# The flag's branch is taken where each engine idles ahead of attention, and the live-tail case stands second and runs to the end

## The chip, the cores and the metric

The kernel runs on the 8 cores of one Trainium2 chip, each with its own rows of the output. The metric is the time on the device of the slowest core, in microseconds. Each core has five engines with a program of their own each: PE (TensorE, matmuls), DVE (VectorE), ACT (ScalarE), POOL (GpSimd) and SP (SyncE, which here only issues DMAs). They meet at semaphores.

## What is computed

```python
x = x + L0_xattn(layernorm(x), ctx, lens, ...)        # project x; add a decayed running sum of rows of ctx, gathered by cumsum(lens)
x = x + L0_ffn(layernorm(x), ...)                     # layernorm, quantised 256->1024, gelu, layernorm, quantised 1024->256
x = x + L1_xattn(ctx, layernorm(x), mask, b)          # attention, 8 heads of 32, keys and values from ctx
x = x + L1_ffn(layernorm(x), ...)                     # quantised 256->1024, 3-tap convolution over rows, silu, quantised 1024->256

# in L1_xattn
logits = einsum('bhqd,bhkd->bhqk', Q, K) + b[0]
logits = logits + -1e+30 * (1.0 - mask)
out = einsum('bhqk,bhkd->bhqd', softmax(logits), V)
```

x has 2048 rows of 256, ctx 1601 rows of 512. The quantised layers round activations to 8 bits by row and weights to -1, 0 or 1 by their mean. The mask of the inputs is 0 for the first 1201 or more of the 1601 keys and 1 for those behind. A key whose mask is below the largest mask gets a logit lower by 1e30, so only keys with the largest mask count. A kernel that finds the largest mask among the last four tiles of 128 keys to be above the largest of the nine tiles before can leave those nine out.

## The kernel before

Each core holds 256 rows in two tiles of 128, and a third, small tile with the two neighbouring rows (the halo) that the convolution needs. The order of work on every engine is written out by hand, and so is each wait. The stages are: the gather and its running sum (X1), the first feed-forward (X2), attention (X3), the second feed-forward with its convolution, and the output.

**The flag.** DVE reduces the mask to two maxima; PE turns them (`mcol_ps`), and DVE writes `flag` (L769), right after it has scaled the gathered rows (U, L764) and before it adds up X1 (L776) and takes its statistics (L778), tile by tile, as PE's running sum (L1201) delivers them in `out_ps`. `flag` is 1 where only the last tiles count.

**The branch.** At attention each of PE, DVE, ACT and POOL waits for the flag, loads it into a register (L301) and compares. The case of the last four tiles (`LIVE_TAIL`) stands first in the program, the case of all 13 tiles (`KT`) second, and the code behind attention after both. With these inputs the flag is 1: an engine falls into the first case and at its end jumps over the second.

**What stands around it.** On PE, the branch comes after the first two tiles' queries have been turned (L1276, L1280) and holds the scores (L1349, L1351), the turning of the weights (L1367) and the weighing of the values (L1386), unit by unit: 17 units, one for each head and tile and one for the halo. Behind it come `weighted_rows(1)` (L1294), which needs DVE's copy L942, the turning of the quantised rows (L1410, L1414), and the second feed-forward (L1433, L1426, L1441, L1446). On DVE, it holds the masking of the scores (L1061), parts of the second tile's preparation and the normalising of the result; `weight_clip(3)` (L739, L741) is its last work, and L1433 waits for it. Behind it comes `undone` (L1079), which needs PE's `h_ps`. Ahead of it stand `scaled2(HALO)` (L849, ending with L665) and the flag's load. On ACT it holds the exponentials (L587) and the copies of the turned weights (L596); behind it comes a table load for Silu (L614). On POOL the last-tiles case is empty.

**Ahead of attention.** POOL copies the keys' high parts (L363, L365) with one power (`rsqrt(5)`, L349) between them that waits for DVE's variance of X1 (L784). PE turns the keys (L1214), waiting for the flag ahead of the fourth group, and then waits for DVE's q1 (L809) to turn it (L1235). ACT copies the turned keys (L514) and then q1 (L524). SP's queue loads the third and fourth weights from 32.9 us on.

Of the kernel before, what the change touches and what calls it, by code (L numbers as in the profile page):

```python
# [81 lines left out]
def build(nc, T, out_d):  # L82
    held = ExitStack()
    with held:
# [249 lines left out]
        def _(pool):  # L334
# [29 lines left out]
            rsqrt(5, rc1[:, :], r1[:, :])  # L364
            g.tensor_copy(Khigh3, Khigh).then_inc(sem["Kcopy"], 1)  # L365

            def weight_round(i):
                pool.wait_ge(sem["wrec"], i + 1)
                g.tensor_scalar(Wst[i], Wst[i], wrec[:, i:i + 1], ROUND, ALU.mult, ALU.add).then_inc(sem["wround_last"], 1)  # L369
            weight_round(1)  # L370

            pool.wait_ge(sem["Km"], 2)
            g.tensor_tensor(Klow, heads(Krest[:, :, :]), Kmiddle, ALU.subtract).then_inc(sem["Kl"], 1)

            pool.wait_ge(ld["ld_rowf"], 48)
            for t in range(NT):
                n = N_OF[t]
                pool.wait_ge(sem["X1"], t + 1)
                g.tensor_tensor(X1b[0:n, t, :], X1[0:n, t, :], b2[0:n, :], ALU.add).then_inc(sem["X1b"], 1)

            pool.wait_ge(ld["ld_mrow"], 16)
            pool.wait_ge(ld["ld_battn"], 16)
            g.tensor_scalar(masktail[:, :], mtail_i[:, :], -1.0, -MASK_STEP, ALU.add, ALU.mult).then_inc(sem["g_step"], 1)
            pool.wait_ge(sem["g_step"], 1)
            g.tensor_scalar(masktail[:, :], masktail[:, :], battn[:, 0:1], None, ALU.subtract).then_inc(sem["maskneg"], 1)
            for t in range(TILES):
                rsqrt(6 + t, rc2[:, t:t + 1], r2[:, t:t + 1])

            rsqrt(8, rc2[0:2, HALO:NT], r2[0:2, HALO:NT])
            pool.wait_ge(sem["rstd"], 8)  # L390
            pool.wait_ge(sem["t2"], 1)
            pool.wait_ge(ld["ld_rowh"], 48)
            wh = w2[0:2, HALO % 2, :]
            g.tensor_scalar(wh, gl[0:2, HALO, :], nmean[0:2, HALO:NT], rc2[0:2, HALO:NT], ALU.add, ALU.mult).then_inc(sem["w2h"], 1)
            pool.wait_ge(sem["w2h"], 1)
            g.tensor_tensor(wh, wh, ln2_g[0:2, :], ALU.mult).then_inc(sem["w2h"], 1)
            pool.wait_ge(sem["w2h"], 2)
            g.tensor_tensor(wh, wh, ln2_b[0:2, :], ALU.add).then_inc(sem["w2h"], 1)  # L398
            rsqrt(9, rp3[:, 0:1], r3[:, 0:1])

            weight_round(2)

            pool.wait_ge(sem["sc2"], NT)
            pool.wait_ge(sem["q2"], 1)
            g.tensor_scalar(t2[0:2, HALO % 2, :], w2[0:2, HALO % 2, :], sc2[0:2, HALO:NT], ROUND, ALU.mult, ALU.add).then_inc(sem["t2"], 1)
            rsqrt(10, rp3[:, 1:2], r3[:, 1:2])
            weight_round(3)
            rsqrt(11, rp3[0:2, HALO:NT], r3[0:2, HALO:NT])

            def rest(nkt, kt0):  # L410

                if nkt == KT:
                    head = slice(0, TAIL * P)
                    pool.wait_ge(sem["w16"], 4)
                    g.dma_start(KTr[:, :, :], T["kT"].rearrange("(k p) n -> p k n", p=P)).then_inc(ld["ld_rest"], 16)
                    g.dma_start(Vrest[:, :, :], T["v"].rearrange("(t p) d -> p t d", p=P)[:, 0:TAIL, :]).then_inc(ld["ld_rest"], 16)
                    g.dma_start(mrest_i[:, :], T["mrow"][head].partition_broadcast(P)).then_inc(ld["ld_rest"], 16)
                    pool.wait_ge(ld["ld_rest"], 48)
                    pool.wait_ge(sem["X2"], NT)
                    g.tensor_copy(maskneg[:, TAIL * P:], masktail[:, :]).then_inc(sem["rest_mask"], 1)  # L420
                    g.tensor_scalar(maskneg[:, head], mrest_i[:, :], -1.0, -MASK_STEP, ALU.add, ALU.mult).then_inc(sem["g_step"], 1)
                    pool.wait_ge(sem["g_step"], 2)
                    g.tensor_scalar(maskneg[:, head], maskneg[:, head], battn[:, 0:1], None, ALU.subtract).then_inc(sem["rest_mask"], 1)
            attention(pool, rest)
            rsqrt(12, rc4[:, 0:1], r4[:, 0:1])
            rsqrt(13, rc4[:, 1:NT], r4[:, 1:NT])

            pool.wait_ge(ld["ld_conv"], 32)
            for p in range(HK // 2):
                c = 2 * p  # L430
                pool.wait_ge(sem["hh"], c + 1)
                if p >= 2:
                    pool.wait_ge(sem["cv2_even"], p - 1)
                g.tensor_tensor(tap[:, p % 2, :], hh[:, c, 2:2 + ROWS], convw[:, c, 2:3].broadcast_to([P, ROWS]), ALU.mult).then_inc(sem["tap"], 1)
                pool.wait_ge(sem["tap"], p + 1)
                pool.wait_ge(sem["cv1"], p + 1)
                g.tensor_tensor(cv2[:, c, :], cv1[:, c, :], tap[:, p % 2, :], ALU.add).then_inc(sem["cv2_even"], 1)

        @block.scalar
        def _(act):  # L440
# [79 lines left out]
            q1T_bank = (5, 6, 7)  # L520
            for t in range(NT):
                n = N_OF[t]
                act.wait_ge(sem["q1T_ps"], t + 1)
                A.activation(q1T[:, :, t * P:t * P + n], bank16(q1T_bank[t])[:, 0:DK * n].rearrange("p (k n) -> p k n", k=DK), ACT.Copy).then_inc(sem["q1T"], 1)  # L524

            A.activation(warm[:, :], roundcol[:, :], ACT.Gelu).then_inc(sem["a_step"], 1)

            def gelu(t):
                n = N_OF[t]
                for a in range(2):  # L530
                    half = slice(a * 512, (a + 1) * 512)
                    act.wait_ge(sem["hp"], 2 * t + a + 1)
                    A.activation(gl[0:n, t, half], gl[0:n, t, half], ACT.Gelu, accum_out=gsum[0:n, t, a:a + 1]).then_inc(sem["gl"], 1)

            def centered(t):
                n = N_OF[t]
                act.wait_ge(sem["nmean"], t + 1)
                if t >= 1:
                    act.wait_ge(sem["gvar"], t)
                A.activation(gc[0:n, 0, :], gl[0:n, t, :], ACT.Square, bias=nmean[0:n, t:t + 1], accum_out=gvar[0:n, t:t + 1]).then_inc(sem["gvar"], 1)  # L540
# [14 lines left out]

            gelu(0)
            gelu(1)
            centered(0)
            keys_turned(LIVE_TAIL)
            gelu(2)  # L560

# [929 lines left out]
```

## Time and profile before

| | |
|---|---|
| median of 3 runs | 167.34 us (165.43 to 167.83) |
| the profiled execution | 167.89 us |
| its slowest core (4), span | 166.1 us |
| spans of the other cores | 159.2 to 163.6 us |
| mean granted clock of core 4 | 0.753, the others 0.774 to 0.788 |
| busy on core 4 | DVE 61%, PE 59%, ACT 48%, POOL 27% of the span |
| chain of waits | PE 37%, DVE 30%, DMA 11%, issue 10%, POOL 6%, ACT 3% |

The span runs from a core's first instruction to its last. The busy shares say that no engine is full. The chain of waits is followed back from the last instruction to what released each step; "issue" in it is time in which an engine waited for nothing that the profile shows. Registers, branches and semaphores are not counted as busy, and a branch has no row of its own.

### The profile page before, as it was taken

Reading aid. Unit: us, or ns where it says so; the run is one execution under the profiler, and the core shown is the slowest. Engines: PE = TensorE matmul, PEld = TensorE weight load, DVE = VectorE, ACT = ScalarE, POOL = GpSimd, SP = SyncE. Lnnn points to the kernel's source line nnn. Section 1 sums busy time; section 2 is a strip of 40 time slices with the busy share of each in tenths; the row PEclk is TensorE's granted clock in tenths of the full one; section 3 lists DMA queues with packets and bytes.
Section 4 is the critical chain, followed back from the end, with each engine's and each line's share of the span. In section 5 each row is a group of like instructions: output and inputs, shape, how many; then the busy total and the mean of one; then the engine's idle time right before and its main releaser. Section 6 shows DMA issues by size and latency. Waiting matters only on the chain.

```text
span 166.1 us, 1771 instructions; the slowest of 8 cores (159.2 to 166.1 us)
## 1 busy us (share of the span) xinstructions
PE 97.9 (59%) x538; PEld 58.5 (35%) x538; DVE 101.9 (61%) x270; ACT 79.1 (48%) x142; POOL 45.4 (27%) x60
## 2 busy tenths in 40 slices
PE   0012359389600970067689999999998115654373
PEld 0012245062600320035325766655645114223262
DVE  0058513552999997855879626656372078498942
ACT  0005054994710699994235576546542212266280
POOL 2001650600459901596453000101000010265000
PEclk9999999955855576555555999999999855555559
DMA  3598965698970000000000000000000000000001
GB/s 48 120 303 147 226 183 194 134 218 218 364 250 30 0 0 0 0 0 0 0 0 4 0 2 0 4 2 0 0 0 6 6 4 2 6 0 0 0 0 63
DMA packets 7567, 10.53 MB, mean 63 GB/s; under 512 B 1264, under 2 KB 6000, under 8 KB 7552
## 3 DMA queue, kind: packets, MB, share of 16 engines
q1 hardware_dynamic: 5648, 8.81, 19.2%
q10 hardware_dynamic: 1712, 0.94, 3.4%
q0 software_dynamic: 192, 0.59, 0.9%
q8 instruction: 7, 0.11, 0.3%
q14 instruction: 8, 0.07, 0.2%
HBM read 10.08 MB, written 0.26 MB: 62 GB/s over the span
## 4 chain that ended last, share of the span: by engine, by line
PE 37%; DVE 30%; DMA 11%; issue 10%; POOL 6%; ACT 3%; SPq 0%; DVEq 0%; PEldq 0%; POOLq 0%; ACTq 0%
PE banks L1386 10%; PE banks L1367 6%; DMA arena<-in_ctx,idx 6%; DMA c<-in_c 5%; PE banks L1201 5%; PE banks L1351 4%; PE banks L1349 4%; POOL rc L349 2%; DVE arena L820 2%; DVE arena L1087 2%; DVE arena L805 2%; PE banks L1446 2%; POOL arena L398 2%; DVE arena L1079 1%; ACT arena L631 1%
## 5 line engine op out<-in xcount | busy, mean ns | idle before, releaser
L1061 DVE CUSTOM_DVE_ANT_0 arena<-banks,masktail 128x512 f32<-128x512 f32 (+1 forms) x17 | 11.7, 687 | 12.5 <-PE banks L1351 11.9
L349 POOL TENSOR_TENSOR rc<-r,halfpow 128x1 f32<-128x1 f32 (+3 forms) x6 | 5.3, 887 | 46.3 <-DVE r L1028 20.3
L1386 PE MATMUL banks<-arena,V 128*32 128x128 f32 x128 | 17.8, 285 | 0.0
L596 ACT ACTIVATE arena<-banks 128x512 f32<-128x512 f32 (+1 forms) x17 | 9.7, 572 | 14.5 <-PE banks L1367 14.5
L587 ACT ACTIVATE arena<-arena,mn 128x512 f32<-128x512 f32 (+1 forms) x17 | 12.2, 717 | 7.1 <-DVE mn L1061 7.1
L1386 PEld LDWEIGHTS banks<-arena,V 128*32 128x32 f32 x128 | 13.1, 113 | 3.2 <-issue 3.0
L1367 PE MATMUL banks<-c,arena 128*128 128x128 f32 (+1 forms) x68 | 11.8, 299 | 0.3 <-PE banks L1382 0.3
L1201 PE MATMUL banks<-arena 128*128 128x256 f32 (+3 forms) x16 | 7.6, 645 | 3.3 <-DVE arena L764 3.3
L1367 PEld LDWEIGHTS banks<-c,arena 128*128 128x128 f32 (+1 forms) x68 | 7.6, 149 | 5.4 <-ACT arena L587 3.9
L455 ACT ACTIVATE W<-staged 128x2048 bf16<-128x2048 f32 x4 | 7.6, 1898 | 3.9 <-DMA staged<-in_w 3.9
L466 ACT ACT_TABLE_LOAD x1 | 1.3, 1283 | 14.5 <-DMA gres<-in_g_res 14.5
L1349 PE MATMUL banks<-KA,QA 128*128 128x512 bf16 x16 | 7.1, 442 | 1.8 <-issue 0.8
L1259 PE MATMUL banks<-ident,q 128*128 128x128 bf16 (+1 forms) x24 | 2.4, 260 | 9.7 <-DVE q L859 9.7
L631 ACT ACTIVATE arena<-arena,convb,convw 128x256 f32<-128x256 f32 x8 | 4.7, 598 | 6.4 <-DVE arena L1079 6.2
L369 POOL TENSOR_SCALAR staged<-staged,wrec 128x2048 f32<-128x2048 f32 x3 | 5.9, 1983 | 5.5 <-DVE wrec L730 5.5
L349 POOL TENSOR_TENSOR rp<-r,halfpow 128x1 f32<-128x1 f32 (+1 forms) x3 | 1.6, 546 | 20.2 <-DVE r L875 20.2
L1351 PE MATMUL banks<-KB,QB 64*128 64x512 bf16 x16 | 7.1, 441 | 0.0
L1426 PE MATMUL banks<-c,arena 128*128 128x128 f32 x16 | 4.5, 434 | 4.1 <-ACT arena L628 4.1
L1235 PE MATMUL banks<-ident,q 128*128 128x128 bf16 (+1 forms) x6 | 0.9, 257 | 9.4 <-DVE q L809 9.4
L1133 PE MATMUL banks<-incl,c 128*128 128x1 f32 x2 | 0.6, 362 | 9.4 <-DMA c<-in_c 9.4
L1433 PE MATMUL banks<-q4T,W 128*128 128x258 bf16 x16 | 4.1, 414 | 3.2 <-DVE arena L1079 2.2
L1269 PE MATMUL banks<-W,q2T 128*128 128x256 bf16 (+1 forms) x24 | 4.8, 366 | 2.1 <-ACT q2T L550 2.1
(229 smaller groups left out, 261.3 us busy)
## 6 DMA issues: line engine op xcount, KB each, us to landing
staged<-in_w SPq DMA_DIRECT2D x4, 1024.0 KB, 18.3
Krow<-in_k SPq DMA_DIRECT2D x1, 512.0 KB, 20.1
row_h<-in_b SPq DMA_DIRECT2D x1, 512.0 KB, 5.7
row_h<-in_ln_g SPq DMA_DIRECT2D x1, 512.0 KB, 7.3
row_h<-in_ln_b SPq DMA_DIRECT2D x1, 512.0 KB, 9.6
V<-in_v SPq DMA_DIRECT2D x1, 512.0 KB, 12.9
KTtail<-in_kT SPq DMA_DIRECT2D x1, 512.0 KB, 14.1
X<-in_x SPq DMA_DIRECT2D x1, 384.0 KB, 10.7
```

What stands on the lines that cost most here:

```text
L349: g.tensor_tensor(out, var, halfpow[0:out.shape[0], 0:out.shape[1]], ALU.pow).then_inc(sem["rstd"], 1)
L369: g.tensor_scalar(Wst[i], Wst[i], wrec[:, i:i + 1], ROUND, ALU.mult, ALU.add).then_inc(sem["wround_last"], 1)
L455: A.activation(W16[i][:, :], Wst[i][:, :], ACT.Abs, accum_out=asum[:, i:i + 1]).then_inc(sem["wabs"], 1)
L587: A.activation(Ex[0:n, u % 2, :], Sc[0:n, u % 2, :], ACT.Exp, bias=mn[0:n, u:u + 1], scale=-1.0, accum_out=esum[0:n, u:u + 1]).then_inc(se ...
L596: A.activation(ET[:, i % 2, 0:b - a, 0:n], bank(4 + i % 2)[:, 0:(b - a) * P].rearrange("p (a n) -> p a n", n=P)[:, :, 0:n], ACT.Copy).then ...
L631: A.activation(cv0[:, c, :], hh[:, c, 1:1 + ROWS], ACT.Identity, bias=convb[:, c:c + 1], scale=convw[:, c, 1:2]).then_inc(sem["cv0"], 1)
L1061: V_.tensor_tensor_reduce(Sc[0:n, u % 2, a * P:b * P], bank(i % 2)[0:n, 0:(b - a) * P], mask[0:n, a * P:b * P], 1.0, 3.0e38, ALU.add, ALU. ...
L1201: last = M(psX[t][0:n, :], Dm[0:w, k, cols[t]], U[0:w, k, :], start=False, stop=k == reach - 1)
L1349: M(o, QA[:, t, h, :], KA[:, h, :], start=True, stop=False)
L1351: last = M(o, QB[r, t, h // 2, :], KB[r, h // 2, :], start=False, stop=True)
L1367: last = TR(bank(4 + i % 2)[:, (j - a) * P:(j - a) * P + n], Ex[0:n, u % 2, j * P:(j + 1) * P], ident[0:n, 0:n])
L1386: last = M(o, v[:, h * DH:(h + 1) * DH], ET[:, i % 2, j - a, :], start=first, stop=final)
```

## The change

The function that makes the branch gets the other order: the all-keys case stands first and the live-tail case second. The flag is turned about: `ALU.is_le` in place of `ALU.is_gt`, so it is 1 where all keys count.

```diff
-        def attention(eng, part):
+        def by_mask(eng, part):
             eng.wait_ge(sem["flag"], 1)
-            only_tail = eng.value_load(flag[0:1, 0:1], min_val=0, max_val=1)
-            with eng.If(only_tail > 0):
+            anywhere = eng.value_load(flag[0:1, 0:1], min_val=0, max_val=1)
+            with eng.If(anywhere > 0):
+                part(KT, 0)
+            with eng.Else():
                 part(LIVE_TAIL, TAIL)
-            with eng.Else():
-                part(KT, 0)
```

What is in the branch now reaches from a point ahead of attention to the end of each engine's program: all of it is moved, unchanged, into a function `after_flag(nkt, kt0)`, which is written out once for each case. Where attention stood, `rest`, `weights`, `scores` and `attend` are called with the case at hand.

```diff
 # POOL
             g.tensor_copy(Khigh2, Khigh).then_inc(sem["Kcopy"], 1)
+            def after_flag(nkt, kt0):
                 rsqrt(5, rc1[:, :], r1[:, :])
                 ...
-            attention(pool, rest)
+                rest(nkt, kt0)
                 ...
+            by_mask(pool, after_flag)
 # ACT
             weight_abs(1)
             for g in range(LIVE_TAIL):
                 keys_turned(g)
+            def after_flag(nkt, kt0):
                 q1T_bank = (5, 6, 7)
                 ...
-            attention(act, weights)
+                weights(nkt, kt0)
                 ...
+            by_mask(act, after_flag)
 # DVE
-            V_.tensor_tensor(flag[0:1, 0:1], mflag[0:1, 1:2], mflag[0:1, 0:1], ALU.is_gt).then_inc(sem["flag"], 1)
+            V_.tensor_tensor(flag[0:1, 0:1], mflag[0:1, 1:2], mflag[0:1, 0:1], ALU.is_le).then_inc(sem["flag"], 1)
+            def after_flag(nkt, kt0):
+                base = steps[0]
                 dve.wait_ge(sem["XB"], 1)
                 ...
-            attention(dve, scores)
+                scores(nkt, kt0)
                 ...
+                steps[0] = base
+            by_mask(dve, after_flag)
 # PE
             for g in range(LIVE_TAIL):
                 if g == len(K_BANKS):
                     pe.wait_ge(sem["flag"], 1)
                     weight_sum(1)
                 keys_turned(g)
+            def after_flag(nkt, kt0):
                 q1T_bank = (5, 6, 7)
                 ...
-            attention(pe, attend)
+                attend(nkt, kt0)
                 ...
+            by_mask(pe, after_flag)
```

So POOL takes the branch after L363, DVE right after it has written the flag (L769), PE after its fourth group of keys (L1214), and ACT after its fourth copy of them (L514).

## Rows read from the trace of the kernel before

**Rows 1.** The cores: span and mean granted clock.
```profile
core 3: 163.6 us, clock 0.780
core 4: 166.1 us, clock 0.753
```

**Rows 2.** Core 4, chain of waits: start us, us, what.
```profile
128.84 3.47 issue
```

**Rows 3.** Core 4, timelines of PE, DVE, ACT: start, us, instruction, [idle before it].
```profile
132.31 0.69 PE L1294 MATMUL banks<-c,arena 128*128 128x128 f32 x2 [4.04 <-issue]
137.79 1.01 PE L1410 MATMUL banks<-c,dq 2*128 2x1 f32 x4 [4.16 <-DVE dq L665]
140.87 1.88 PE L1433 MATMUL banks<-q4T,W 128*128 128x258 bf16 x8 [0.96 <-DVE W L741]
...
128.40 0.42 DVE L942 COPY arena<-banks 128x256 f32<-128x256 f32 x1 [0.22 <-PEq L1400]
143.24 0.76 DVE L1079 TENSOR_TENSOR arena<-banks,undo 128x258 f32<-128x258 f32 x2 [2.47 <-PE banks L1433]
...
128.39 1.28 ACT L614 ACT_TABLE_LOAD   x1 [1.99 <-issue]
```

**Rows 4.** Core 4, timeline of PE inside attention.
```profile
110.58 0.44 PE L1294 MATMUL banks<-c,arena 128*128 128x128 f32 x2
```

**Rows 5.** Core 4, DMA queues, 128 to 132 us: packets, MB, share.
```profile
q8 instruction: 1, 0.02, 2.1%
q14 instruction: 1, 0.01, 0.7%
```

**Rows 6.** Core 4, by stage: stretch, length, busy by engine (PE to POOL), clock, DMA, GB/s.
```profile
128.00:130.00 2.00, 0.27 (x3) 0.00 (x1) 0.75 (x4) 1.49 (x2) 0.00 (x0) 1.00 0.06 12
132.00:134.00 2.00, 1.33 (x6) 1.00 (x6) 0.91 (x3) 0.54 (x2) 0.00 (x0) 0.50 0.03 8
33.00:41.00 8.00, 7.27 (x16) 3.44 (x16) 3.27 (x10) 6.23 (x5) 0.00 (x0) 0.50 0.98 216
```

**Rows 7.** Core 4, timelines of DVE and PE at the branch.
```profile
83.05 0.18 DVE L665 TENSOR_SCALAR dq<-am,wq 2x1 f32<-2x1 f32 x1
84.11 0.69 DVE L1061 CUSTOM_DVE_ANT_0 arena<-banks,masktail 128x512 f32<-128x512 f32 x1 [0.89 <-PE banks L1351]
...
82.41 0.61 PE L1351 MATMUL banks<-KB,QB 64*128 64x512 bf16 x1
```

**Rows 8.** Core 4, timeline of DVE behind the flag.
```profile
34.52 0.15 DVE L769 TENSOR_TENSOR flag<-mflag 1x1 int32<-1x1 f32 x1
...
41.40 0.41 DVE L776 TENSOR_TENSOR X<-banks,XB 2x256 f32<-2x256 f32 x1 [1.85 <-PE banks L1201]
```

**Rows 9.** Core 0, timeline of DVE behind the flag.
```profile
32.30 0.15 DVE L769 TENSOR_TENSOR flag<-mflag 1x1 int32<-1x1 f32 x1
...
35.68 0.41 DVE L776 TENSOR_TENSOR X<-banks,XB 2x256 f32<-2x256 f32 x1 [0.59 <-PE banks L1201]
36.13 0.42 DVE L778 BATCH_NORM_STATS2 bn<-X 2x6 f32<-2x256 f32 x1
```

**Rows 10.** Core 4, timelines of POOL, PE, ACT ahead of attention.
```profile
42.88 1.04 POOL L349 TENSOR_TENSOR rc<-r,halfpow 128x3 f32<-128x3 f32 x1 [10.17 <-DVE r L784]
...
53.33 0.39 PE L1235 MATMUL banks<-ident,q 128*128 128x128 bf16 x2 [9.05 <-DVE q L809]
...
53.76 0.39 ACT L524 ACTIVATE q1T<-banks 128x256 bf16<-128x256 bf16 x1 [7.62 <-PE banks L1235]
```

**Rows 11.** Core 4, DMA, 34 to 50 us: busy tenths in 40 slices; one queue.
```profile
DMA  9798994698598979989999999999999998754333
...
q14 instruction: 2, 0.02, 0.3%
```

**Rows 12.** Core 4, DMA issues over the span: median us from issue to landing.
```profile
arena<-in_ctx,idx POOLq DMA_INDIRECT x3, 10.3
```

**Rows 13.** Core 4, the end of the chain of waits.
```profile
160.74 2.70 PE banks L1446 x16
```

More of the change, by code:

```diff
@@ L375, in _ @@
[L375 to L394, printed above, removed]
@@ L517, in _ @@
                 keys_turned(g)
[L520 to L533, printed above, removed]
@@ L1116, in _ @@
[L1116 to L1125 removed]
+                step(quant_scale(sc1[:, :], am1[:, :]))
@@ new lines, in after_flag, with hidden @@
+                weight_clip(0)
+                weight_clip(1)
+                def hidden(t):
+                    n = N_OF[t]
+                    dve.wait_ge(sem["dq1"], 1)
+                    for a in range(2):
+                        half = slice(a * 512, (a + 1) * 512)
+                        dve.wait_ge(sem["up_ps"], 2 * t + a + 1)
+                        V_.scalar_tensor_tensor(gl[0:n, t, half], bank(UP_BANKS[t][a])[0:n, :], dq1[0:n, t:t + 1], b1[0:n, half], ALU.mult, ALU.add).then_inc(sem["hp"], 1)
@@ new lines, in weighted, with spans @@
+                def weighted(t):
+                    dve.wait_ge(sem["att"], (1, 3)[t])
+                    V_.tensor_copy(attT[:, :, :], bank(PV_BANK[t])[:, 0:D].rearrange("p (k n) -> p k n", k=DK)).then_inc(sem["attT"], 1)
+                def spans(t):
+                    mine = [u for u, (h, tile) in enumerate(us) if h is not None and tile == t]
+                    a, b = mine[0], mine[-1] + 1
+                    return [(a, HALO_AT), (HALO_AT + 1, b)] if a < HALO_AT < b else [(a, b)]
@@ new lines, in after_flag @@
+                dve.wait_ge(ld["ld_rowh"], 48)
+                hidden(0)
+                hidden(1)
+                negative_mean(0)
+                gained(0)
+                hidden(2)
+                negative_mean(1)
+                variance2(0)
+                normed(0)
+                negative_mean(2)
+                scaled2(0)
+                variance2(1)
+                gained(1)
+                normed(1)
+                variance2(HALO)
+                quantized2(0)
+                scaled2(1)
@@ new lines, in after_flag @@
+                step(dequant_scale(dq5[:, :], am5[:, :], wq[:, 3:4]))
+                for i in range(TILES):
+                    dve.wait_ge(sem["t5"], i + 1)
+                    settled()
+                    for half in (slice(0, H // 2), slice(H // 2, H)):
+                        V_.tensor_scalar(q5[:, i, half], t5[:, i, half], ROUND, None, ALU.subtract).then_inc(sem["q5"], 1)
+                settled()
+                for i in range(TILES):
+                    dve.wait_ge(sem["down5_ps"], i + 1)
+                    V_.scalar_tensor_tensor(Y[:, i, :], bank(i)[:, 0:D], dq5[:, i:i + 1], X3[:, i, :], ALU.mult, ALU.add).then_inc(sem["Y"], 1)
```

1227 lines of the change are left out of this document (606 added, 621 removed).

## The prediction

> **What bounds the kernel now.** I read the cores first. In the profiled execution core 4 ends last, with a span of 166.1 us, core 3 next with 163.6 [rows 1]. So the time is core 4's, and what a change gives on it counts as long as no other core takes its place. The chain of waits of core 4 comes second: no engine bounds the whole, work passes from one to another, and now and then the chain shows "issue", an engine that stands still though nothing the profile shows holds it. The longest of these behind attention, 3.47 us at 128.84, lies where PE leaves its attention branch, ahead of the turning of the last weighted rows, L1294 [rows 2].
>
> The timeline of each engine there says what that is. PE's L1294 starts at 132.31 after 4.04 us of idle, while what it needs, DVE's copy L942, was done at 128.40 + 0.42 = 128.82. DVE starts L1079 at 143.24 after 2.47 us without work. ACT starts a table load, which waits for nothing on another engine, at 128.39 after 1.99 us put down to issue [rows 3]. The same L1294 for the other tile stands inside the branch, at 110.58, with no idle before it at all [rows 4]. What differs is the jump over the all-keys case. In 128 to 132 us, when the kernel's own DMA queues move nothing, one packet passes on each of the two instruction queues [rows 5]. I read that as code being fetched after a jump. So a jump costs ACT 2.0, DVE 2.5 and PE 3.5 to 4.0 us here, each including the start-up of the next instruction.
>
> By the Trainium skill (Runtime: NRT & Kernel Launch, section Instruction fetch mechanics), code is streamed in sequence, and a taken branch out of the two pages at hand waits for a DMA of the target's page. The gaps and packets above agree. The rule also says that the new jump, over a longer stretch of code, is not free: the change moves that price rather than deleting it. This is what the rivals turn on.
>
> **The change, part by part.** The inputs take the live-tail case. Before, it stands first: entering costs a load of the flag and a comparison, leaving costs a jump. After, it stands second and runs to the end of each engine's program: entering costs the same plus a jump, leaving costs nothing. All four engines read the flag long before attention. The order of the work on each engine, every DMA issue and every wait among engines stays; SP's queue is not touched, and POOL's later work only moves into the function.
>
> *Out, PE.* After: L1294 starts when DVE's copy ends at 128.82, plus 0.1 for the semaphore, so at 128.9 instead of 132.3: 3.4 us, all on the chain [rows 2, 3]. Beyond that, the granted clock is still 1.00 (2.4 GHz) in 128 to 130, before the engine has stood idle, and 0.50 (1.2 GHz) in 132 to 134, after it has [rows 6]. The L1294 pair takes 0.69 at the low level [rows 3] and 0.44 at the high one [rows 4], so 0.3 more with what follows it closely. Nothing is late next: the pair's reader L933 is on DVE, which has only two short reciprocals left, and ACT's table load starts 1.9 us earlier too, ahead of its first copy of undo.
>
> *Out, DVE.* PE's L1433 starts at 140.87, when the last weights are clipped, and its eight matmuls take 1.88, thus 0.47 for the first pair [rows 3]. L1079 could start at 140.87 + 0.47 + 0.1 = 141.4 instead of 143.24: 1.8 us. What comes next (ACT's L631, POOL's L434) waits for L1079, and moves with it.
>
> *In, DVE.* From the end of L665 at 83.05 + 0.18 = 83.23 to L1061 at 84.11 there are 0.88 us, though its scores were there at 82.41 + 0.61 = 83.02 [rows 7]: the load of the flag and the comparison. With them gone L1061 starts about 0.1 after L665: 0.8 us, less if another wait catches it. Bounds 0 and 0.8; I take 0.8, since PE has to wait for that L1061 to refill the bank. PE and ACT load the flag while they wait for others: nothing.
>
> Sum: 3.4 + 0.3 + 1.8 + 0.8 = 6.3 us.
>
> *The new entries.* DVE writes the flag until 34.52 + 0.15 = 34.67, loads it, compares, jumps. The price J from the flag to the next instruction is 0.88 plus DVE's own jump of 2.5: 3.4 us. Bounds when DMA is quiet: 0.88 + 2.0 = 2.9 from ACT, 0.88 + 4.0 = 4.9 from PE. On core 4 DVE has little to do meanwhile: two X1 tiles with their statistics, 36.13 + 0.42 - 35.68 = 0.87 us each by core 0's rows [rows 9], before the third, which PE delivers at 41.40 [rows 8]. If DVE is back by 41.40 - 2 x 0.87 - 34.67 = 5.0 us, nothing is late. So the cover is PE's L1201, and J = 3.4 costs core 4 nothing. Where PE runs L1201 faster the cover is thin: on core 0 it is 35.68 - 1.74 - 32.45 = 1.5 us [rows 9], so there 1.9 us are lost and 4.4 gained; core 0's span is not core 4's by some 6 us, and it stays behind. Core 3 would need a loss 2.5 above core 4's to pass it.
>
> The other engines' cover: POOL is idle from 32.71 and next wanted at 42.88, 8.2 after the flag. PE is idle for 9.05 us until 53.33, ACT for 7.62 until 53.76, both long after the flag [rows 10]. I cost these at nothing; without cover each would cost its 2 to 4 us.
>
> What the quiet tail can't show is the price of a fetch while weights stream in: the DMA engines are 0.98 busy in 33 to 41 us [rows 6]. Bounds: no more than above; and the gathers, which land 10.3 us after their issue under load [rows 12], in place of 2.5, thus J = 0.88 + 10.3 = 11.2. I take the low end: between 34 and 50 us packets of an instruction queue pass while the DMA row stands at 9 [rows 11], so they are not held back to the end, and the gathers are many packets each whose descriptors POOL writes first. By the skill (DMA: Bandwidth & Descriptors, section Queues, rings and completion order) each DMA engine takes turns between queues by whole packets, which would put a single fetch near its quiet price; the 10.3 us of the gathers speaks against counting on it.
>
> **Forecast.** Core 4: 166.1 - 6.3 = 159.8 of span. The profiled execution took 167.89, 1.8 above its span, so 161.6 after; from the median of 167.34, which is 0.55 below it, 161.0. I say 161.4 us. About 2% (3.3 us) is what a measurement of this kernel can tell from no change.
>
> **Rivals.**
>
> *A fetch somewhat slower under load*, J of 5 to 8 us: core 4 loses J - 5.0, up to 3.0, giving 161.4 to 164.4. For: the DMA engines are full. Against: packets pass. 15%.
>
> *A fetch as slow as a gather*, J = 11.2: core 4 loses 11.2 - 5.0 = 6.2 and gains 6.3, so 167.3 at most, no change. 8%.
>
> *A fetch that waits for the weights*, the one that ends slower: if the instruction queue were served only as the data queues run dry, near 50 us (the DMA row falls to 3 tenths there [rows 11]), J is 15.3; DVE is late by 10.3, and the time is 161.4 + 10.3 = 171.7. It decides from J = 14.6 on. Against it are the packets in that stretch. 4%.
>
> *The gaps are not the jumps*, or the new case ends in a costly jump too: if PE's 3.7 stay and only DVE's 2.6 go, 164.8. For: the profile names no more than "issue". Against: ACT, DVE and PE all show it at the same place of their program, and rows 4 show L1294 without it. 4%.
>
> *The clock stays up in the tail*, as PE no longer stands idle for 4 us: its last matmuls on the chain take 2.70 us at the low level [rows 13] and would take half, with the turnings ahead of them some 2 us less, 159.4 in all. Against: DVE's normalising still leaves PE idle for 4.16 us after L1294 [rows 3]. 3%.
>
> That leaves 66% for the forecast. Its own width is the In term (0 to 0.8), half a microsecond for which core ends last, and the same for the difference of median and profiled execution: 160.2 to 162.6. The range must hold 8 in 10, so it takes in the first rival and a little of the tail clock: 159.8 to 164.5. Faster by over 2% (under 164.0): 0.66 + 0.15 + 0.03 = 0.84; within 2%: 0.08 + 0.04 = 0.12; slower: 0.04.
>
> **What the profile after would show.** The flag's loads at some 35 us on DVE and POOL and near 44 to 46 on PE and ACT. The second L1294 within 0.2 us of L942's end, at the high clock. L1079 some 0.6 after L1433 starts. The first L1061 within 0.2 of L665 or of its scores. No instruction packet just ahead of L1294 or L1079 beside an idle engine. DVE's three L776 close together; the last ends where PE's L1201 puts it on a slow core, and up to 2 us later than that on a fast one. I am wrong if DVE comes back more than 5 us after the flag, if POOL, PE or ACT is late at its first instruction behind the jump, or if the gaps stay.

## The result: slower, 172.3 us

The changed kernel takes 172.3 us (median of 10 runs, 171.2 to 172.9), the kernel before 167.1 (10 runs beside it): a ratio of 1.032, with a 95% interval of 1.027 to 1.036. The forecast was 161.4 in a range of 159.8 to 164.5, so sign and range both missed. Some executions fall into a slower state at a lower clock: every ratio in this document compares fast ones alone, the medians take in all, and the profiled executions of a_weights_held and placed, two kernels of the table further down, were slow ones.

The profiled execution took 173.47 us. Its page begins, and its table of cores says:

```profile
span 171.6 us, 1769 instructions; the slowest of 8 cores (163.0 to 171.6 us)
PE 32%; DVE 31%; issue 15%; DMA 11%; POOL 6%; ACT 3%; DVEq 1%; SPq 0%; PEldq 0%; POOLq 0%; ACTq 0%
```

```profile
core 3: 163.0 us, clock 0.759
core 4: 166.0 us, clock 0.783
core 5: 171.6 us, clock 0.771
core 6: 170.6 us, clock 0.780
```

The second line of the page is the chain of waits by share: "issue" has grown from 10% to 15%, on a kernel whose exits from the branch were to disappear. The slowest core is another one too: core 5 at 171.6, while core 4, the slowest of before, is as long as it was [rows 1].

The timeline of DVE on core 5 (start us, us, instruction, [idle before it <- what ended it]) shows where the time is:

```profile
34.76 0.15 DVE L773 TENSOR_TENSOR flag<-mflag 1x1 int32<-1x1 f32 x1
48.64 0.42 DVE L782 TENSOR_TENSOR X<-banks,XB 128x256 f32<-128x256 f32 x1 [13.73 <-issue]
...
49.44 0.41 DVE L782 TENSOR_TENSOR X<-banks,XB 128x256 f32<-128x256 f32 x1
...
50.23 0.40 DVE L782 TENSOR_TENSOR X<-banks,XB 2x256 f32<-2x256 f32 x1
50.65 0.42 DVE L784 BATCH_NORM_STATS2 bn<-X 2x6 f32<-2x256 f32 x1
53.64 0.30 DVE L788 BATCH_NORM_AGGREGATE mv<-bn 128x2 f32<-128x6 f32 x3 [2.56 <-issue]
```

From the end of the flag at 34.91 to the first X1 at 48.64 DVE does nothing for 13.73 us, though PE had delivered long before (its running sum, L1207, ends at 38.03): the three L782 run close together once DVE is back. This is the J of the prediction. Over the eight cores it is 7.9 to 13.7 us, 10.65 in the mean. Then DVE stands once more, 2.56 us ahead of L788 (2.5 to 4.5 over the cores, 3.2 in the mean), a wait that the prediction did not have at all.

The chain of waits of core 5 at the same place (start us, us, what) splits the 13.73:

```profile
34.92 0.03 issue
34.94 0.55 DVEq L301
...
35.81 0.46 issue
36.28 0.07 DVEq L302
36.35 12.22 issue
...
51.08 2.55 issue
```

The flag's register load takes 0.55 us, and the comparison with its branch instruction is over at 36.35, 1.44 us behind the flag; the 12.22 us behind it, in which DVE does nothing that the profile shows, are put down to the jump. They are on the chain. What hangs on DVE came later with it. Timelines of PE, ACT and POOL on core 5:

```profile
64.67 0.40 PE L1242 MATMUL banks<-ident,q 128*128 128x128 bf16 x2 [23.58 <-DVE q L815]
65.10 0.39 ACT L527 ACTIVATE q1T<-banks 128x256 bf16<-128x256 bf16 x1 [21.95 <-PE banks L1242]
54.22 1.04 POOL L349 TENSOR_TENSOR rc<-r,halfpow 128x3 f32<-128x3 f32 x1 [21.27 <-DVE r L790]
```

The idle times of [rows 10] have grown from 9.05, 7.62 and 10.17 us to over 21. None of them ends in "issue": each ends with the engine's input, from DVE or from what waits for DVE. So the early jumps of PE, ACT and POOL are hidden here, and DVE's is the loss. (That they stay hidden when DVE is on time is seen in dve_at_attention below.)

The other side of the change did what it was to do. Core 4, the exit of PE's and DVE's case:

```profile
133.97 0.42 DVE L948 COPY arena<-banks 128x256 f32<-128x256 f32 x1 [0.22 <-PEq L1407]
134.45 0.44 PE L1301 MATMUL banks<-c,arena 128*128 128x128 f32 x2 [0.61 <-DVE arena L948]
142.76 2.74 PE L1440 MATMUL banks<-q4T,W 128*128 128x258 bf16 x12 [0.96 <-DVE W L745]
143.48 0.76 DVE L1083 TENSOR_TENSOR arena<-banks,undo 128x258 f32<-128x258 f32 x2 [0.82 <-PE banks L1440]
```

These answer to [rows 3]: the last turning (L1294 before, L1301 now) starts 0.06 us after DVE's copy instead of 3.49, its pair takes 0.44 instead of 0.69, and L1083 follows PE by 0.72.

**The ledger.** I cut every core at the same instructions and took means over the eight cores of each kernel's profiled execution, so that which core happens to be last plays no part:

| stretch | before | after | difference |
|---|---|---|---|
| end of the flag to DVE's aggregate of X1 (L782 in before, L788 in after) | 4.74 | 16.25 | +11.5 |
| to PE's turning of q1 | 11.25 | 11.25 | 0 |
| to DVE's first masked scores | 30.77 | 29.87 | -0.9 |
| to PE's last turning of weighted rows | 47.80 | 44.85 | -2.95 |
| to DVE's first hidden tile (L1079, L1083) | 10.82 | 9.04 | -1.8 |
| to the last output, and the end of the span | 22.86 | 23.19 | +0.3 |

So 11.5 us more at the new entry against 5.3 less behind it: +6.2 in the mean over the cores, +5.2 in the time of the slowest.

### The profile page after: what moved, and what is told of

It reads as the page before. It is cut to its first block, busy times and chain, and to the rows that moved or that the text cites. A ratio compares the mean times of both kernels' runs of the same rounds, so it can differ in the third digit from the quotient of the medians.

```text
span 171.6 us, 1769 instructions; the slowest of 8 cores (163.0 to 171.6 us)
## 1 busy us (share of the span) xinstructions
PE 95.7 (56%) x538; PEld 57.7 (34%) x538; DVE 101.7 (59%) x270; ACT 79.0 (46%) x142; POOL 45.4 (26%) x60
## 4 chain that ended last, share of the span: by engine, by line
PE 32%; DVE 31%; issue 15%; DMA 11%; POOL 6%; ACT 3%; DVEq 1%; SPq 0%; PEldq 0%; POOLq 0%; ACTq 0%
PE banks L1393 9%; DMA arena<-in_ctx,idx 6%; PE banks L1374 6%; DMA c<-in_c 5%; PE banks L1358 3%; PE banks L1356 3%; POOL rc L349 2%; DVE arena L826 2%; PE banks L1453 2%; DVE arena L1091 2%; DVE arena L811 2%; DVE arena L768 2%; POOL arena L399 2%; DVE arena L1083 1%; ACT arena L634 1%
## 5 line engine op out<-in xcount | busy, mean ns | idle before, releaser
L1066 DVE CUSTOM_DVE_ANT_0 arena<-banks,masktail 128x512 f32<-128x512 f32 (+1 forms) x17 | 11.7, 687 | 11.2 <-PE banks L1358 10.7
L527 ACT ACTIVATE q1T<-banks 128x256 bf16<-128x256 bf16 (+1 forms) x3 | 0.8, 313 | 22.3 <-PE banks L1242 22.3
L782 DVE TENSOR_TENSOR X<-banks,XB 128x256 f32<-128x256 f32 (+1 forms) x3 | 1.2, 408 | 13.7 <-issue 13.7
```

The costliest lines, as they stand in the source:

```text
L1066: V_.tensor_tensor_reduce(Sc[0:n, u % 2, a * P:b * P], bank(i % 2)[0:n, 0:(b - a) * P], mask[0:n, a * P:b * P], 1.0, 3.0e38, ALU.add, ALU. ...
```

## The experiments

The theory after this result: (T) a jump's code comes over the DMA engines that the kernel's loads are filling, and costs DVE 8 to 14 us there instead of the 3 to 4 of the quiet tail. Rivals: (D) the jump is dear because it goes further through the program than the old ones; (E) several engines fetch at once and hold each other up; (F) it only shows that the new order makes something else late. All runs are read by the stretch from the flag to the aggregate and by all that lies behind it, in means over the cores of the profiled execution, and by the time against before:

| kernel | ratio to before (95%) | median us | J | flag to aggregate | aggregate to end |
|---|---|---|---|---|---|
| before | | 166.6 to 167.1 | | 4.7 | 123.5 |
| after | 1.032 (1.027 to 1.036) | 172.3 | 10.7 | 16.3 | 118.2 |
| a_held | 0.988 (0.981 to 0.996) | 165.1 | 5.2 | 8.8 | 118.7 |
| b_held | 0.990 (0.982 to 0.998) | 165.5 | | 4.1 | 123.7 |
| second_only | 0.984 (0.973 to 0.995) | 165.8 | | 4.7 | 122.4 |
| dve_alone | 1.041 (1.033 to 1.049) | 173.6 | 9.1 | 14.3 | 121.5 |
| pad | 1.021 (1.011 to 1.030) | 169.6 | 10.1 | 12.6 | 118.3 |
| a_held_pool_late | 0.998 (0.994 to 1.002) | 165.4 | 5.3 | 8.9 | 118.3 |
| dve_at_attention | 0.995 (0.989 to 1.002) | 166.4 | | 5.1 | 122.5 |
| placed | 0.966 (0.956 to 0.975) | 161.8 | | 4.5 | 118.7 |
| a_held_pad | 0.981 (0.973 to 0.989) | 162.6 | 5.3 | 7.7 | 118.5 |
| a_weights_held | 1.013 (1.003 to 1.023) | 169.9 | 9.9 | 12.6 | 118.2 |
| placed_held | 0.969 (0.962 to 0.976) | 161.0 | | 4.4 | 118.4 |

J is left out where DVE does not jump at the flag.

### The loads held back until the jumps are over

a_held is the changed kernel with SP's loads behind a semaphore that each engine raises once it is in its case:

```diff
+            sp.wait_ge(sem["ran_dve"], 1)
+            sp.wait_ge(sem["ran_pool"], 1)
             # row_h x3, mtail_i
...
+            sp.wait_ge(sem["ran_pe"], 1)
+            sp.wait_ge(sem["ran_act"], 1)
             # V, KTtail, weights 2 and 3
```

> The changed kernel, with SP's later loads held back until the jumps are over: the three row_h rows and the tail mask wait until DVE and POOL have both come out of their jump, V, the turned tail keys and the third and fourth weights until PE and ACT have too (one semaphore for each engine, raised right behind the jump). Theory 1, the loads slow the code's fetch: DVE's gap from the flag to its first L782 falls from 8 to 14 us to about 3.4 (under 5), its second stall ahead of L788 (2.5 to 4.5) nearly goes, and the time is near 167.1 - 6.3 plus up to 2 for late loads, 161 to 163. Rival 2, the fetch is slow because the target lies far or cold, whatever else DMA does: the gap stays at 8 or more and the time at 171 or more. Rival 3, it is slow because several engines fetch at once: the gap stays too, as the engines still jump together.

b_held holds the same loads back in the kernel before, until X1 and the turned keys are there, as the control:

```diff
+            sp.wait_ge(sem["X1"], 1)
             # row_h x3, mtail_i
...
+            sp.wait_ge(sem["Kab"], LIVE_TAIL)
             # V, KTtail, weights 2 and 3
```

> The kernel before, with the same loads held back about as long and in the same order: row_h and the tail mask until DVE's first X1, V, the turned tail keys and the last two weights until ACT's fourth copy of the keys. No branch is moved. All theories: 167 within 1 us, as the third weight is needed near 69 us and lands near 60; if the held loads cost something themselves, it shows here and belongs to the version above as well.

DVE's timeline on core 0 of a_held, and the DMA view of 33.0 to 35.4 us, in which DVE waits for its code (packets, MB, share of 16 engines):

```profile
32.89 0.15 DVE L779 TENSOR_TENSOR flag<-mflag 1x1 int32<-1x1 f32 x1
38.28 0.42 DVE L788 TENSOR_TENSOR X<-banks,XB 128x256 f32<-128x256 f32 x1 [5.24 <-issue]
...
40.43 0.41 DVE L788 TENSOR_TENSOR X<-banks,XB 2x256 f32<-2x256 f32 x1 [0.48 <-issue]
```

```profile
DMA packets 2, 0.02 MB, mean 7 GB/s; under 512 B 0, under 2 KB 0, under 8 KB 0
q14 instruction: 2, 0.02, 2.6%
```

With no load in flight J is 5.1 to 5.4 us on every core instead of 7.9 to 13.7. The second wait has moved up to the third L788 and shrunk to 0.4 to 2.3 us, 1.0 in the mean; the held loads start as soon as DVE and POOL run. The jump is the same, its distance too, and only the traffic differs: that supports T and speaks against D. But J did not come down to the 3.4 expected, nor the time to 161 to 163; nor had b_held been expected below 166. Both kernels come out 1.0 to 1.2% below before, and their intervals overlap almost wholly, so the change is worth nothing on top of the hold: its 5.0 us behind the aggregate (123.7 against 118.7) are paid by 4.7 at the entry (4.1 against 8.8). Even without loads in its way DVE's early jump takes back nearly all that the exits give.

### The order of the cases alone

second_only has the live tail second and to the end, but takes the branch where it was, at attention, on all four engines:

```diff
-            def after_flag(nkt, kt0):      # began right behind the flag
...
+            def after_flag(nkt, kt0):      # begins with the scores
+                scores(nkt, kt0)
```

> All four engines branch at attention as in the kernel before, but the live-tail case stands second and reaches to the end of the program, so each jumps on entering, with the DMA queues quiet, and not on leaving. Theory 1: PE and DVE lose 2 to 3 us near 82 us and get back 3.7 + 1.8 behind attention, 163 to 165. Rival 2 (far or cold target): the entry costs 8 us or more, 169 or more. Rival 3 (engines fetching at once): PE, DVE and ACT jump within 3 us of each other, so the entry costs far more than the exits, which lie apart, did: 167 or more.

Core 4, the entry of DVE and PE (the first scores, masked and made), and the DMA view from 80.6 to 84.3 us:

```profile
84.33 0.69 DVE L1064 CUSTOM_DVE_ANT_0 arena<-banks,masktail 128x512 f32<-128x512 f32 x1 [3.67 <-issue]
```

```profile
82.12 0.61 PE L1355 MATMUL banks<-KA,QA 128*128 128x512 bf16 x1 [3.50 <-issue]
```

```profile
DMA packets 2, 0.02 MB, mean 7 GB/s; under 512 B 0, under 2 KB 0, under 8 KB 0
q8 instruction: 1, 0.02, 1.8%
q14 instruction: 1, 0.01, 0.8%
```

Here DVE jumps over its all-keys case from attention on in quiet DMA, and the flag, the comparison and the jump cost it 3.6 to 3.9 us: the quiet price of 3.4 that the prediction worked out, within half a microsecond. D had the entry at 8 us or more, so this speaks against it as well. The exits are gone as in the changed kernel: from PE's last turning to DVE's first hidden tile both take 9.04 us. The stretch to the first scores grows by 2.8 us, and attention and its exits together take 4.1 less. From flag to end it is 1.2 us below before in the trace; the time is lower by 1.6% (0.5 to 2.7), which holds that value; the median is 165.8, above the 163 to 165 expected.

### DVE alone, and DVE alone at attention

dve_alone moves DVE as the change does and leaves PE, ACT and POOL as before. dve_at_attention is its complement: the changed kernel with DVE's branch back at attention, live tail second.

```diff
 # dve_alone
-            by_mask(pe, after_flag)          # act and pool likewise
+            attention(pe, attend)            # at attention, live tail first
...
 # dve_at_attention
-            def after_flag(nkt, kt0):        # behind the flag
...
+            def after_flag(nkt, kt0):        # ahead of scores
+                scores(nkt, kt0)
```

> Only DVE takes the branch early, right behind the flag, as in the changed kernel; PE, ACT and POOL branch at attention, live tail first, as before. Theory 1: DVE's gap behind the flag stays at 8 to 14 us with its second stall, and without PE's gain the time is 167.1 - 2.6 + 11.5 = 176, the 11.5 being what the changed kernel lost against the sum (172.3 - 167.1 + 6.3). Rival 3 (POOL's and DVE's fetches stand in each other's way): the gap falls to 5 or less and the time to 165 to 168. Rival 2: as theory 1.

> The changed kernel with DVE's branch back at attention, live tail still second and to the end; PE, ACT and POOL branch early as in the changed kernel, under the loads. If DVE's early jump is the whole loss, DVE pays 2.8 more on entering (its gap ahead of the first scores 3.7 instead of 0.9) and gets 1.8 back, PE 3.7: near 164.5. If the early jumps of PE and ACT are late as well, PE's L1242 or ACT's L527 shows idle put down to issue rather than to DVE's q, and the time is up to 168.

With DVE alone early most of the loss is there (flag to aggregate is 9.5 us above before, in the changed kernel 11.5) and PE's gain is not: 1.041, the slowest of all, though not the 176 us expected. With DVE late and the other three early the kernel is at 0.995 (0.989 to 1.002), and flag to aggregate is back at 5.1 us. So neither F nor a late POOL, PE or ACT is needed: DVE's early jump is the loss. (The 164.5 us expected of the second kernel were not reached: the stretch from the first scores to PE's last turning shrinks by 2.6 us, not by 3.7.) Core 0 of dve_alone, DVE's timeline, and the DMA view of the two stretches from the flag on (34.2 to 39.3, 39.3 to 40.0):

```profile
34.06 0.15 DVE L778 TENSOR_TENSOR flag<-mflag 1x1 int32<-1x1 f32 x1
42.47 0.42 DVE L787 TENSOR_TENSOR X<-banks,XB 128x256 f32<-128x256 f32 x1 [8.26 <-issue]
...
47.49 0.30 DVE L793 BATCH_NORM_AGGREGATE mv<-bn 128x2 f32<-128x6 f32 x3 [2.59 <-issue]
```

```profile
DMA packets 678, 1.20 MB, mean 236 GB/s; under 512 B 38, under 2 KB 437, under 8 KB 678
q1 hardware_dynamic: 678, 1.20, 96.4%
...
DMA packets 121, 0.21 MB, mean 300 GB/s; under 512 B 6, under 2 KB 49, under 8 KB 119
q1 hardware_dynamic: 119, 0.19, 90.4%
q14 instruction: 2, 0.02, 10.6%
```

This is the finest reading of the cause. For 5.1 us after the flag 678 packets of the loads pass and not one of code; then two code packets pass within 0.7 us, and DVE runs 2.6 us behind the second. In a_held the first packet starts 1.9 us after the flag on core 0. Taken from the start times of q14's packets on all cores:

| kernel | flag to first code packet, mean (range) | first packet to DVE running, mean |
|---|---|---|
| a_held | 2.0 (1.9 to 2.2) | 3.2 |
| a_held_pad | 1.9 (1.9 to 2.0) | 3.3 |
| a_held_pool_late | 2.1 (2.0 to 2.3) | 3.2 |
| dve_alone | 6.0 (4.7 to 7.4) | 3.1 |
| pad | 6.2 (4.8 to 9.1) | 3.9 |
| a_weights_held | 6.0 (4.8 to 6.9) | 3.9 |
| after | 6.0 (4.7 to 7.0) | 4.6 |

The loads cost some 4 us before the first packet moves. Behind it a fetch with DVE alone early is no slower than in quiet (3.1 against 3.2). Where POOL jumps at the same time as DVE and loads are in flight, 0.8 to 1.5 us come on top.

No view says which engine a packet is for, and one of these may not belong to the jump. In before and in b_held, where nothing jumps at the flag, one packet of q14 passes there too: 4.6 to 7.0 us behind the flag with the loads in flight (5.5 in the mean), 1.4 to 3.0 with the loads held (1.9). So code that nobody jumps to comes as much later under the loads as the jump's. Of the second packet, which must be the jump's if the first is not, the same holds: it starts 6.7 us behind the flag in dve_alone and 2.6 in a_held_pool_late, in the mean, and DVE runs 2.4 and 2.7 us behind it.

The Trainium skill (DMA: Bandwidth & Descriptors, section Queues, rings and completion order) has each DMA engine take turns between queues by whole packets, each typically of 9 to 17 descriptors and at most of 64. The 678 packets of the trace are some 42 for each of the 16 engines, an estimate by even shares; how many of them make one turn of that rule no view here shows, so the trace neither bears it out nor contradicts it. Whether the fetch's request reaches its queue late, or stands ready and waits for its turn, stays open.

### POOL's jump at the same time

a_held_pool_late is a_held with POOL's branch back at attention, so that SP waits for DVE's jump alone:

```diff
             sp.wait_ge(sem["ran_dve"], 1)
-            sp.wait_ge(sem["ran_pool"], 1)
...
-            by_mask(pool, after_flag, "ran_pool")
+            attention(pool, rest)
```

> The changed kernel with the loads held back, and POOL's branch back at attention, so that DVE fetches alone behind the flag. With loads held and POOL jumping at the same moment DVE's gap was 5.1 to 5.4 us; at attention, with DMA quiet, it was 3.6 to 3.9. If the 1.5 between them is POOL's fetch, the gap falls to about 3.7 and the time by up to 1.5 against the held version (165.1): 163.6 to 164.5. If it is what DMA still carries, the gap stays at 5.

J stays at 5.2 to 5.4 us and the stretches are those of a_held to 0.4 us. (The ratios, 0.988 and 0.998, come from separate comparisons, and their intervals barely overlap.) In quiet DMA a simultaneous fetch by POOL costs nothing, so E falls there; under load the last column of the table above gives it at most 1.5 us of J.

### Which loads

a_weights_held holds back the third and fourth weights alone, until PE and ACT have jumped. The smaller loads (row_h, mask, V, the keys), 2.8 MB together by the DMA issues of the trace, go out ahead of the flag as in the changed kernel.

```diff
+            sp.wait_ge(sem["ran_pe"], 1)
+            sp.wait_ge(sem["ran_act"], 1)
             load_weight(sp, 2)
             load_weight(sp, 3)
```

> The changed kernel with only the third and fourth weights (2 MB) held back until PE and ACT have jumped; row_h, V, the turned tail keys and the tail mask (2.3 MB) are issued ahead of the flag as in the changed kernel. If a fetch is slowed by whatever data is in flight at the time, DVE's gap stays near 8 to 11 us, since those 2.3 MB still are, and the second stall of 2.5 to 4.5 shrinks; time 168 to 171. If it is the length of the whole backlog that counts, the gap falls to 7 or less, and the time to 167 or less.

J is 7.9 to 12.4, 9.9 in the mean: nearly that of the changed kernel, and far above the 5.2 of a_held on every core. The two weights that the prediction's last rival for DVE's jump named as the obstacle are not needed for it; what SP had issued before them is enough. What the two weights do make is the second wait: ahead of the aggregate DVE now loses 0.35 us in the mean (1.0 at worst) instead of 2.5 to 4.5. By then the other loads have landed. Core 0 from 42 to 44 us, in this kernel and then in the changed one (busy by engine, clock, DMA share, GB/s):

```profile
42.00:44.00 2.00, 0.00 (x0) 0.00 (x0) 0.91 (x3) 0.00 (x0) 0.00 (x0) 0.50 0.07 17
...
42.00:44.00 2.00, 0.00 (x0) 0.00 (x0) 0.12 (x1) 0.00 (x0) 0.00 (x0) 0.50 0.92 309
```

### The second wait

The second stop, ahead of L788, comes six instructions after DVE has begun. In dve_alone, where the packets are fewest, one of q14 starts 1.7 to 2.0 us before the stop ends, on every core. I took the stop for a wait for the next stretch of code, asked for only when DVE runs, and moved the borders of the stretches: pad puts 24 instructions into the all-keys case, which is never run with these inputs.

```diff
+                if nkt == KT:
+                    for _ in range(PAD):
+                        V_.memset(resum[:, 0:1], 1.0)
```

> The changed kernel with 24 small memsets more in DVE's all-keys case, which is not run with these inputs: they only move DVE's live-tail code 24 instructions further back. Theory 1a, DVE's second stall (2.5 to 4.5 us ahead of L788) is the fetch of the next stretch of code, which begins a dozen instructions behind the jump's target: moved back, the target lies at a stretch's beginning and the stall goes, the time falls by 2.5 to 4 to 168.5 to 170. Rival, the stall is a wait of another kind (statistics, semaphores): it stays and the time is 172.

Core 0 of pad:

```profile
44.47 0.42 DVE L783 TENSOR_TENSOR X<-banks,XB 128x256 f32<-128x256 f32 x1 [8.04 <-issue]
...
46.48 0.42 DVE L785 BATCH_NORM_STATS2 bn<-X 2x6 f32<-2x256 f32 x1
46.93 0.30 DVE L789 BATCH_NORM_AGGREGATE mv<-bn 128x2 f32<-128x6 f32 x3
```

The wait is gone on every core, though the loads are as before, and J is not (8.0 to 13.2). Flag to aggregate shrinks by 3.7 us, and the median is 169.6 instead of 172.3, with instructions that are never executed; the two kernels were timed beside before and not beside each other, and their ratios, 1.021 (1.011 to 1.030) and 1.032 (1.027 to 1.036), leave room for less. With the loads held the wait is worth less: a_held_pad, which is a_held with the same 24, has none either, and its flag-to-aggregate stretch is 1.1 us shorter (8.8 to 7.7).

> The held version of the changed kernel (row_h and the tail mask after DVE's and POOL's jumps, the rest after PE's and ACT's) with the 24 memsets in DVE's unused all-keys case. In the held version DVE's gap is 5.1 to 5.4 us and there is no second stall; at attention the gap is 3.6 to 3.9. If the 1.5 between them is the next stretch's fetch, begun at once because the target lies near a stretch's end, the gap falls to 3.6 to 3.9 and the time to about 163.6. If it is something of the place in the program (flag just written, SP's wait), the gap stays at 5.2 and the time at 165.

It leaves J at 5.3, though. So moving the target by 24 instructions does not touch the 1.5 us by which J in quiet exceeds the 3.7 of second_only. With POOL late as well (a_held_pool_late) the trace has two code packets ahead of DVE's start, 0.3 to 0.6 us apart, and one at attention, and DVE runs some 2.7 us after the last of them in the one and 2 us in the other. Whether the early jump asks for two, or one of them is the packet that b_held shows there without a jump, is open. The 162.6 us of a_held_pad stand against 165.1 of a_held, more than the 1.1 us explains; the two were not timed side by side, and I take no more from it than that it is faster than before.

### The jumps where both the engine and the DMA are idle

If T holds, the gains at the exits can be had without the loss. In placed, PE takes its branch ahead of turning the second layer's quantised rows (near 61 us) and ACT ahead of turning the queries, both with the live tail second and to the end. POOL and DVE keep theirs at attention with the live tail first. DVE leaves its case early, behind `halo_weighted`, where it waits for PE anyway, with `weight_clip(3)` moved to unit 14 of attention:

```diff
-            attention(dve, scores)
+            attention(dve, scores)      # its live tail now ends with last_tiles' first half
+            last_two_tiles()            # halo_third, weighted(1), ... last_rows([HALO, 1], 13)
...
-                    weight_clip(3)      # behind last_tiles
+                    between.append((14, lambda: weight_clip(3)))
```

> Each engine jumps where it idles and DMA is quiet. PE takes its branch after all keys are turned (near 61 us, idle for 9 us), live tail second, to the end; ACT ahead of its first queries' copy (near 77, idle 3.7), the same way. POOL and DVE branch at attention with the live tail first, as before, but DVE leaves it after the halo's weighing (near 124, where it waits 3.2 us for PE), and its last weight clip moves into attention. Theory 1: no jump is late, L1294 follows L942 by 0.6 and L1079 follows L1433 by 0.8: 167.1 - 3.7 - 1.8 - 0.5 = 161 to 162. Rival 2 (far target): PE's jump at 61 costs over 9 and shows ahead of L1266, and the time stays at 165 or more.

> The version with each engine's jump where it idles and DMA is quiet, and the later loads held back as in the kernel before with held loads (row_h and the tail mask until DVE's first X1, V, the turned keys and the last two weights until ACT's fourth copy of the keys). If the hold's own 1.0% adds to the 3.4% of the placement, the time is 160 to 161; if the hold's 1% was noise, 161.8 again.

placed_held adds b_held's hold. Core 3 of placed_held:

```profile
124.14 0.41 DVE L974 TENSOR_TENSOR X<-banks,XB 2x256 f32<-2x256 f32 x1 [3.17 <-PE banks L1319]
125.71 0.44 PE L1313 MATMUL banks<-c,arena 128*128 128x128 f32 x2 [0.61 <-DVE arena L955]
133.53 2.76 PE L1452 MATMUL banks<-q4T,W 128*128 128x258 bf16 x12 [0.48 <-ACT q4T L634]
134.28 0.76 DVE L1097 TENSOR_TENSOR arena<-banks,undo 128x258 f32<-128x258 f32 x2 [2.23 <-PE banks L1452]
```

DVE's exit lies in the 3.17 us ahead of L974, which it spends waiting for PE in any case. PE's exit is gone, and the first hidden matmul starts on ACT's copy of the quantised rows instead of on DVE's last clip. Flag to aggregate is that of before, and so is the stretch from PE's turning of q1 to the first scores (30.8 and 30.7 us), so the new jumps of PE and ACT cost nothing. Some 0.5 us of the gain is the moved clip and no jump: from PE's last turning to DVE's first hidden tile it is 8.6 us, where the changed kernel has 9.0. placed is at 0.966 (0.956 to 0.975) and placed_held at 0.969 (0.962 to 0.976), 161.8 and 161.0 us: both beat both kernels, and the hold's 1% does not add to placed as far as these intervals tell. 161.0 is close to what the forecast promised for the change, and is reached by keeping the savings at the exits, without its entry on DVE and with one clip moved.

## Why the prediction was wrong

**What bounds the kernel, and that the gaps are jumps: right.** The idle of PE and DVE ahead of L1294 and L1079 vanished with the jump in every kernel that took it out.

**Out, PE (3.4 + 0.3): right in its mechanism, a little high in its size.** Over the cores of before L1294 stands 3.1 to 3.5 us behind the copy it needs, 3.3 in the mean; now 0.06. The pair takes 0.44 instead of 0.69. The stretch that holds the gap shrinks by 2.95 only; what takes back the rest inside attention is open.

**Out, DVE (1.8): right in its mechanism.** L1079 follows its first matmul by 0.72 us instead of 2.26 in the mean, 1.5 less; with the clock's part the stretch shrinks by 1.8, where the sum had 1.8 and 0.3 for the two. All three gains together came to 5.65 us against 6.3.

**In, DVE (0.8): right,** 0.9 measured.

**The end: 0.3 more, and not foreseen.** It is small (b_held, in which no branch is moved, has 0.2 of it). I gave the clock in the tail a chance to rise. On core 5 it is the other way: in the last 5 us the granted clock is 0.78 where the same core of before had 0.84,

```profile
166.60:171.60 5.00, 2.33 (x12) 1.36 (x9) 0.97 (x2) 0.00 (x0) 0.00 (x0) 0.78 0.16 52
```

and the last matmuls of the chain (L1453) take 3.39 us, where the same core of before had 2.88 and core 4 the 2.70 of [rows 13]. That the lower level lasts longer there is seen; why it does was not tested.

**PE, ACT and POOL at the new entries cost nothing: right,** by the waits of their first instructions shown above, and by dve_at_attention, where DVE is on time and flag to aggregate is within 0.4 us of before.

**The new entry on DVE: wrong, and this step decided.** The bounds were 2.9 and 11.2 us, and I took 3.4, the low end. Measured are 10.65 in the mean and 13.7 on the slowest core, at and above the high end. The reason given, that packets of an instruction queue pass between 34 and 50 us while the DMA engines are full [rows 11], was a true row read wrongly. It shows that a packet is not held to the end of the loads. It doesn't show how long the packet had been wanted, and in before nothing had jumped in that stretch, so no engine could be seen waiting for it. b_held shows what was missing: with the loads out of the way the first of these packets passes 3.6 us earlier, at 1.9 us behind the flag instead of 5.5. The nearest row with a request and a landing under that load was the gathers' 10.3 us [rows 12], and I set it aside with reasons about descriptors that no row of the trace bore out. It would have put the time near 167.

**The second wait, 3.2 us in the mean, stood in no term.** The working treated a jump as one price paid once. The runs fit a second fetch, of the code behind the target: a code packet passes 1.7 to 2.0 us before the stop ends (dve_alone), the stop shrinks when the DMA engines are free by then (a_weights_held), and it goes when the target is moved by 24 instructions (pad).

**The cover: wrong too.** 5.0 us was a fair reading of core 4 in that one execution, in which its PE ran L1201 at the lower level (0.50 in 33 to 41 us [rows 6]), and by it the new entry was costed at nothing. On six of the eight cores of before the aggregate comes 4.1 us behind the flag, not 7.6, and the cover is core 0's 1.5. Nor is core 4 the slowest by nature: in the eleven executions of before timed beside the last kernels, six different cores are the slowest. So the early entry loses time even in quiet DMA, where J is 5.2 and not 3.4: a_held pays 4.7 us for it against b_held. With loads in flight core 5, with the longest J, took over as the slowest; the working had weighed such a change of place only for core 3.

**The rivals.** "A fetch that waits for the weights", 171.7 us, given 4%, came out nearly in the number and not in its mechanism: with the two weights held J hardly moves, and code passes while the loads are under way. The DMA view of core 5 of the changed kernel from 40.3 to 45.6 us has six code packets beside loads that fill the engines:

```profile
q1 hardware_dynamic: 923, 1.75, 97.2%
q8 instruction: 2, 0.03, 4.8%
q14 instruction: 4, 0.03, 2.8%
```

"As slow as a gather" had J right to 0.6 us in the mean and fell short by the second wait and by the cover. The chances were at fault: 66% stood on the low end of an interval whose other end had the only row measured under the same load.

## What to carry to other kernels

A branch's price is set by what the DMA engines carry when it is taken: here 3.6 to 3.9 us for flag, comparison and jump on DVE in quiet at attention, 5.0 to 5.5 in quiet at the flag, and 8 to 14 there under loads. Place it where the engine waits anyway and the loads have landed, and look for the exits as well as the entry: one engine's case may end early where it waits, another's may run to the end. When a cost is known only in another state of the machine, take the row measured under the same load, even of another kind of transfer, over the row of the same kind in quiet; and ask of a packet seen passing how long it was awaited. Take the cover of a wait from the usual core, and not from the one that happened to be slowest.

## What the runs showed of the hardware

- The flag's load into a register takes 0.55 us on DVE, 0.47 to 0.50 on the others.
- Where DVE jumps at the flag in quiet DMA, the first packet of q14 starts 1.9 to 2.3 us behind the flag; with loads in flight 4.7 to 9.1 us behind it. Where nothing jumps, 1.4 to 3.0 and 4.6 to 7.0. The code packets are of 8 KB on one instruction queue (q14) and of 16 on the other (q8).
- A second wait six instructions behind the jump takes 2.5 to 4.5 us under load; with the loads held until the jump is over it comes two instructions earlier and takes 0.4 to 2.3. 24 instructions that never run removed it in both.
- A wait of SP that keeps loads back until X1 has begun gave 1.0% (0.2 to 1.8) in b_held, in a kernel whose loads have time until attention; added to placed it gave nothing (0.969 against 0.966).
